# Where VectorE makes the carry between groups in two graph attention layers of a fused graph network

## The diff under test

In layer two the carry was VectorE's first stage of an iteration, for group i - 3, right behind the own loop of the iteration before. Now it is made one iteration earlier for the same group (lag 2), ahead of the own loop. In layer three it was the first stage too, for group i - 4; now it is made one iteration earlier for the same group (lag 3), ahead of the residual sum (`finish`) and the shift. The functions themselves are the same.

```diff
@@ attention_two, VectorE @@
-            weave(dve, [stage(3, carry_in), stage(0, edge_scores), stage(2, subtract_max), stage(7, shift), stage(1, scans),
-                        stage(6, finish), stage(2, messages), stage(1, masks), stage(4, own_loop)])
+            weave(dve, [stage(0, edge_scores), stage(2, subtract_max), stage(7, shift), stage(1, scans), stage(6, finish),
+                        stage(2, messages), stage(1, masks), stage(2, carry_in), stage(4, own_loop)])
@@ attention_three, VectorE @@
-            weave(dve, [stage(4, carry_in), stage(2, maxima), stage(3, messages), stage(5, divide), stage(2, masks),
+            weave(dve, [stage(2, maxima), stage(3, messages), stage(5, divide), stage(2, masks), stage(3, carry_in),
                         stage(6, finish), stage(7, shift)])
```

## The computation

```python
def _L2_gnn_ref(x, edge_index, W, att_src, att_dst, bias):    # 4 heads, with an own loop for each node
    loop = jnp.arange(N, dtype=edge_index.dtype)
    src = jnp.concatenate([edge_index[0], loop])
    dst = jnp.concatenate([edge_index[1], loop])
    ...
    e_max = jax.ops.segment_max(e, dst, num_segments=N)
    e_exp = jnp.exp(e - e_max[dst])
    denom = jax.ops.segment_sum(e_exp, dst, num_segments=N)
    alpha = e_exp / denom[dst]
    msgs = h[src] * alpha[:, :, None]
    out = jax.ops.segment_sum(msgs, dst, num_segments=N)
    out = jax.nn.relu(out.reshape(N, HEADS * OUT_CH) + bias)
    norm = jnp.sqrt(jnp.sum(out * out, axis=-1, keepdims=True))
    return out / jnp.maximum(norm, 1e-12)

def _L3_gnn_ref(x, W_u, b_u, W_v, src, dst):                  # 8 heads
    e = s_u[src] + s_v[dst]
    e = jnp.where(e >= 0, e, 0.2 * e)
    m = jax.ops.segment_max(e, dst, num_segments=n_nodes)
    e_exp = jnp.exp(e - m[dst])
    denom = jax.ops.segment_sum(e_exp, dst, num_segments=n_nodes)
    probs = e_exp / denom[dst]
    msg = xh[src] * probs[:, None, :]
    return jax.ops.segment_sum(msg, dst, num_segments=n_nodes)

x = _layernorm(x + _L2_gnn_ref(x, edge_index, L2_gnn_W, ...))
x = _layernorm(x + _L3_gnn_ref(x, L3_gnn_W_u, L3_gnn_b_u, L3_gnn_W_v, src, dst))
```

## Baseline

| | us |
|---|---|
| median of 3 runs | 6180.39 (6171.59 to 6186.08) |
| the profiled execution, its own time | 6175.78 |
| span of its trace | 6174.1 |
| busy in the span: TensorE, VectorE, ScalarE, GpSimd | 4241.2, 4751.7, 2890.5, 4174.2 |
| mean granted TensorE clock | 0.769 |

### Profiler output for the unedited kernel

One profiled execution on the slowest core, in us unless ns is written; L12 is line 12 of the kernel. 1 busy time (PEld: TensorE's weight loads), 2 busy tenths in 40 slices (PEclk: granted clock), 3 DMA queues, 4 the chain that ended last, 5 costly groups with the idle time before them and its releaser, 6 DMA issues. The chain is left out here.

```text
span 6174.1 us, 87417 instructions
## 1 busy us (share of the span) xinstructions
PE 4241.2 (69%) x17850; PEld 2779.3 (45%) x17850; DVE 4751.7 (77%) x16435; ACT 2890.5 (47%) x6695; POOL 4174.2 (68%) x4121
## 2 busy tenths in 40 slices
PE   5569776435988866475454777777487777588885
PEld 3347454223766645364332444444354444244443
DVE  7868786884777767697676988888698888487776
ACT  1246375432433335465444666666344444344443
POOL 3767365664777767575664777777677777577775
PEclk8789998557999988798656877778555555698886
DMA  2542345995444437555886777777544444233332
GB/s 69 151 87 66 56 139 128 317 322 124 146 136 142 140 91 245 166 169 158 258 286 209 265 261 270 260 262 268 212 136 135 139 131 121 80 111 107 110 108 65
DMA packets 791356, 1026.01 MB, mean 166 GB/s; under 512 B 365679, under 2 KB 584347, under 8 KB 778476
## 3 DMA queue, kind: packets, MB, share of 16 engines
q1 hardware_dynamic: 608588, 674.13, 34.5%
q0 software_dynamic: 169856, 348.27, 18.8%
q10 hardware_dynamic: 12576, 0.20, 0.1%
HBM read 622.92 MB, written 480.53 MB: 179 GB/s over the span
## 5 line engine op out<-in xcount | busy, mean ns | idle before, releaser
L1583 PE MATMUL l_acc<-l_x,l_same 128*128 128x256 f32 x1200 | 406.7, 499 | 294.0 <-DMA l_x<-a_rows,l_at 91.2
L2042 PE MATMUL n_prod<-wg,n_xT 128*128 128x264 f32 x1568 | 598.7, 518 | 0.0
L1521 POOL DMA_INDIRECT l_x<-h_rows,l_at x400 | 425.6, 1064 | 198.3 <-issue 110.9
L1921 POOL DMA_INDIRECT n_more<-sum_rows,n_at x392 | 427.5, 1091 | 137.6 <-issue 116.5
L754 PE MATMUL so_rank<-so_hot,ltri 128*128 128x256 bf16 x800 | 267.8, 335 | 341.0 <-DVE so_hot L652 335.6
L1583 PEld LDWEIGHTS l_acc<-l_x,l_same 128*128 128x128 f32 x1200 | 286.9, 251 | 388.7 <-issue 102.1
L1942 POOL TENSOR_SCALAR n_y<-n_x,n_deviation,n_root 128x256 f32<-128x256 f32 x392 | 298.3, 769 | 143.5 <-DVE n_x L1902 129.2
L2042 PEld LDWEIGHTS n_prod<-wg,n_xT 128*128 128x128 f32 x1568 | 342.6, 242 | 111.1 <-issue 32.6
L2008 ACT ACTIVATE n_rec<-n_more,n_off,n_root 128x256 f32<-128x256 f32 x392 | 203.5, 590 | 320.8 <-DVE n_deviation L1826 320.8
L782 POOL DMA_INDIRECT s_sorted<-so_rows,so_at x200 | 204.6, 1023 | 190.1 <-DVE so_at L713 128.5
L612 ACT ACTIVATE n_y<-n_x,n_off,n_rs 128x256 f32<-128x256 f32 x392 | 203.1, 589 | 244.8 <-DVE n_off L604 244.8
(11 more groups left out here) (451 smaller groups left out, 14484.5 us busy)
## 6 DMA issues: line engine op xcount, KB each, us to landing
x_rows<-n_rec SPq DMA_DIRECT2D x98, 1056.0 KB
h_rows<-l_h SPq DMA_DIRECT2D x100, 512.0 KB
l_old<-h_rows SPq DMA_DIRECT2D x100, 512.0 KB
n_x<-x_in SPq DMA_DIRECT2D x98, 512.0 KB
a_rows<-n_y SPq DMA_DIRECT2D x98, 512.0 KB, 4.7
n_x<-a_rows SPq DMA_DIRECT2D x98, 512.0 KB
x_rows<-n_x SPq DMA_DIRECT2D x98, 512.0 KB
out<-n_y SPq DMA_DIRECT2D x98, 512.0 KB, 3.9
```

The source lines that it names most:

```text
L1521: pool.indirect_dma_start(x[:, u, k, :], None, table[:, :], bass.IndirectOffsetOnAxis(ap=at[:, u, k:k + 1], axis=0), bounds_check=rows - 1 ...
L1583: last = pe.matmul(acc[:, t.slot(accs), k, :], same[:, t.slot(4), k, :], x[:, t.slot(4), k, :], start=True, stop=True)
L1921: pool.indirect_dma_start(more[:, v, k, :], None, c.sum_dram[:, :], bass.IndirectOffsetOnAxis(ap=at[:, v, k:k + 1], axis=0), bounds_check= ...
L2042: last = pe.matmul(prod[:, k, 0:HALF], xT[:, t.slot(2), f, k * P:(k + 1) * P], c.wg[:, f, :], start=False, stop=(f == 1))
```

## Timing with the edit

Slower: a run takes 0.59% more time than it did.

The change makes the kernel slower: 6210.1 us against 6179.12 us, ratio 1.0059 with a 95% interval of 1.0043 to 1.0075. The profiled execution after spans 6202.8 us, before 6174.1 us.

A forecast was written before the change was run, and what follows sets the result against it. The prediction took VectorE to bound layer two and TensorE layer three. With nothing counted for layer two, 57.7 us gained and 45 given back in layer three made about 12 us less: 6168 us, range 6135 to 6200.

The forecast's parts named there:

- What bounds layer three: Layer three: TensorE sets the pace, busy 638.84 of 760 us, against VectorE's 589.31.
- ceiling for a gain: Layer three: TensorE's carry wait, 57.7 us in 31 groups of 50, is the most the change can gain.
- The gain: Layer three: the carry starts earlier, so TensorE's first accumulation no longer waits for it, 57.7 us gained.
- The loss: Layer three: residual sum starts about 0.9 us later, delaying statistics, ScalarE and next totals; 50 x 0.9 = 45 us.
- every cost stays: Whole kernel: nothing is added or removed, and every operation costs what it did before.
- The other side: Layer three, 19 groups without carry wait: sum held up to 2 us, TensorE delayed 38 us; about 6200 us; slower 0.25.
- Layer two: Layer two: carry and own loop trade places, VectorE sets the pace; nothing or a few microseconds either way.

## Review

### Why the prediction was wrong

**What bounds layer three.** The prediction took TensorE for the bound, by its 638.84 busy us of 760. The step failed. GpSimd was busy 572.53 us in the same window, but with 548 issues of indirect DMAs (gathers and scatters) and 0.30 us between any two, a gap in which nothing is waited for and which busy time leaves out: 572.53 + 548 x 0.30 = 737 of 760 us. Nearly all of the rest are waits that come after the last gather. With three quarters of layer three's scatters left out, and all work of TensorE and VectorE kept, the kernel took 6096.65 us instead of about 6176: GpSimd was the bound. So a wait of TensorE was no ceiling for a gain.

**The gain.** 57.7 us of TensorE's wait for the carry were to be taken away. They were: 4.6 us are left. None of it became time, since TensorE only came sooner to rows that GpSimd had not yet gathered: its wait for gathered rows grew from 20.6 to 74.0 us. Part of that growth is GpSimd's own delay; but with the carry placed right behind the residual sum, where GpSimd's issues took no longer than before, the carry wait still fell by 33 us, the wait for rows rose by 27, and layer three became no shorter.

**The loss, and the main cause.** The prediction gave back 45 us: the residual sum was to start 0.9 us later in each of 50 groups, and this was to reach TensorE over ScalarE. Both the size and the path were wrong. The 0.9 us came from one group. VectorE waited 74.8 us in 45 groups for the last total ahead of the carry, and the sum began at the median 4.50 us after the division ahead of it, where it had begun 2.56 us after it, so about 2 us later. And what that did was something else: it lengthened GpSimd's issues, a cost that the prediction had kept as it was ("every cost stays"). An issue of GpSimd that begins early in a long VectorE instruction with two SBUF inputs does not end until about 0.8 us after that instruction. Before, issues that began within the residual sum did so 1.13 us into its 1.23 us and went unhindered; after, the median is 0.37 us and 31 of them take over 1.4 us, and with the forward scan of the maxima the count of such issues went from 33 to 91. GpSimd's issues in layer three grew from 625.1 to 668.6 us, and the layer from 758.6 to 800.0 us.

That all issues met the sum at 1.13 us before was no accident. The division (1.23 us, two SBUF inputs) holds an issue too, until about 0.85 us after its end. The next issue follows 0.30 us later, so about 2.38 us after the division began; it takes 1.00 us, and with another 0.30 us the one behind it begins 3.68 us after the division began. The sum began 2.56 us after the division in all groups but the first and the last three, and so was met about 1.12 us in. A wait of changing length between division and sum (2.97 to 6.54 us from one start to the other, in all groups but the first and the last two) breaks this spacing.

That the held issues are the cause, and not the delay of TensorE over ScalarE, was shown by cutting the three operations of 128x1024 (message product, division, residual sum) into four pieces each: the issues fell to 632.0 us, the layer to 770.3 us and the kernel to 1.0011 of the time before, although ScalarE waited for the row statistics even longer than in the full change, 205.5 against 192.0 us (105.2 before). In the old order the same pieces gave 765.1 us for the layer and 1.0004 for the kernel. So of the 41 us that the order costs the layer some 5 are left when the pieces are in both; layer two's gain hides them in the kernel's time. That the pieces would also speed up the old order, by 10 to 20 us, was expected and did not come: the holds moved to the forward scan. With the carry behind the residual sum, and so no wait ahead of it, the issues took 626.0 us, the layer 763.3 us and the kernel 0.9979; in that run both the added holds and the delay are gone.

By the Trainium skill, page "SBUF — State Buffer", section "Who interferes with whom", a VectorE instruction with two SBUF inputs contends with a GpSimd instruction that reads SBUF. The traces agree: held issues began in the residual sum, the scans and the products, all with two SBUF inputs, while 45 issues after the change began in the four statistics instructions (L546, one input) and took together 0.2 us above their floor. Most of these began late in them. The better comparison is the kernel with the new order and the pieces, where a statistics instruction and a piece of the residual sum are about equally long, 0.35 and 0.36 us: 13 issues that began 0.08 to 0.12 us into the statistics took 0.94 to 0.97 us, 9 that began 0.05 to 0.16 us into the residual sum took 1.08 to 1.22 us. The same section reports that tensor_tensor was seen not to stall a DMA; here the issues of indirect DMAs, which read their row numbers from SBUF, were held by it, and the measurement decides.

**The other side.** The prediction priced a slower case at 6200 us: the residual sum, held back, delays ScalarE's work and through it TensorE. The size is close by luck, the reason is another. That delay is real but hidden: with GpSimd relieved of a quarter of its issues the new order took 6128.81 us against 6096.65, 32 us more.

**Layer two.** The prediction held that the carry and the own loop only trade places there, worth nothing or a few microseconds; the stretch fell from 795.2 to 787.8 us, and four traces of each order put the gain at about 8 us. TensorE's carry wait of 112.5 us is gone there, and its wait for the messages grew from 71.3 to 134.4 us: it waits for the same engine at another place.

**The range** of 6135 to 6200 us did not hold 6210.1. It was built on TensorE's waits, and a longer issue on GpSimd was not among its terms; that term measured 43.5 us.

### What to carry to other kernels

For each engine add the gaps between back-to-back instructions to its busy time before naming the bound; an engine whose gaps all have the same shortest length sets the pace. The label "issue" alone does not tell: here it also stands on waits of up to 8.8 us. Where GpSimd issues indirect DMAs back to back, VectorE's long instructions with two SBUF inputs are part of its cost, and any reordering of VectorE, or a wait put ahead of such an instruction, can move them into each other: count the issues over their floor in both traces. If the input of an instruction may not be there yet, put it behind the work that can go ahead without waiting, even where its result would be welcome early.

### What the runs showed of the hardware

An indirect DMA issue on GpSimd took 0.94 to 1.02 us undisturbed. Where it began inside a 1.23 us tensor_tensor of two SBUF inputs it ended 0.81 to 0.87 us after that instruction's end in all 31 long cases (over 1.4 us) in the residual sum: begun 0.33 us into it, it took 1.74 us, begun 0.17 us ahead of it or 1.14 us into it, 0.97 to 1.00 us. The very first moments are an exception: an issue that began 0.03 us into the residual sum took 0.99 us, and it was the sum that took 1.28 instead of 1.23 us; two that began 0.02 and 0.03 us into the message product before took 1.01 us, and the product 1.28 and 1.29. In the forward scan, of 8 partitions by 512 elements, the held issues ended 0.75 to 0.84 us after, so an instruction over 8 partitions holds an issue too. Apart from these cases VectorE's own instruction was not lengthened: the residual sum's median was 1225 ns before and 1226 ns after. Four pieces in its place keep VectorE busy longer, 72.2 us for 200 against 61.2 us for 50, and hold GpSimd less.
